# Unsplit F32 projections, and a causal mask written into PSUM by TensorE

**Trace summary.** The page is one execution under the profiler, slowest core; times in us unless marked ns, Lnnn a source line. Parts: engine busy times, 40 slices in busy tenths (PEclk is TensorE's granted clock), DMA queues, the critical chain, the costliest instruction groups (busy, mean ns, idle before and its releaser), DMA issues.

```text
span 385.8 us, 9903 instructions
## 1 busy us (share of the span) xinstructions
PE 344.1 (89%) x3498; PEld 257.3 (67%) x3498; DVE 319.1 (83%) x1372; ACT 222.1 (58%) x352; POOL 191.7 (50%) x220
## 2 busy tenths in 40 slices
PE   7698899998989789999898898998988989887784
PEld 7354465447465568788787787787877878775553
DVE  6768787885725887999999999999999999999832
ACT  0885666764544274665574665745756556464741
POOL 2221541234132154564855846748558476585575
PEclk9999999999999998999999999999999999998988
DMA  7986734660727132624617437256173362441002
GB/s 250 342 280 164 217 116 129 143 225 1 260 69 274 56 124 100 219 68 157 221 53 225 139 112 245 78 175 194 54 249 118 134 216 83 147 145 49 31 30 82
DMA packets 46553, 57.59 MB, mean 149 GB/s; under 512 B 2664, under 2 KB 39080, under 8 KB 46504
## 3 DMA queue, kind: packets, MB, share of 16 engines
q1 hardware_dynamic: 46504, 56.96, 45.6%
HBM read 16.78 MB, written 12.58 MB: 76 GB/s over the span
## 4 chain that ended last, share of the span: by engine, by line
PE 57%; DVE 31%; ACT 5%; issue 3%; POOL 1%; DMA 1%; POOLq 0%; DVEq 0%; ACTq 0%
DVE masked L475 13%; PE ps L721 12%; PE ps L794 8%; PE ps L709 7%; PE ps L757 7%; PE ps L775 6%; DVE qk_part L456 4%; PE ps L689 4%; PE ps L682 4%; DVE act L437 4%; DVE o_norm L492 3%; PE ps L811 3%; PE ps L658 2%; DVE xn L484 2%; PE ps L728 2%
## 5 line engine op out<-in xcount | busy, mean ns | idle before, releaser
L475 DVE CUSTOM_DVE_ANT_0 masked<-ps,causal 128x256 bf16<-128x256 f32 (+1 forms) x512 | 147.4, 350 | 10.5 <-PE ps L757 8.8
L596 ACT ACTIVATE arena<-ps 128x1024 f32<-128x1024 f32 x96 | 98.5, 1026 | 81.5 <-PE ps L775 81.4
L332 POOL TENSOR_SCALAR_AFFINE_SELECT arena<-arena 128x512 f32<-128x512 f32 (+1 forms) x96 | 74.2, 793 | 74.3 <-ACT arena L596 74.2
L757 PE MATMUL ps<-stack 63*128 63x256 f32 (+1 forms) x512 | 49.1, 290 | 15.6 <-DVE row_max L475 15.6
L775 PE MATMUL ps<-stack 64*128 64x256 f32 (+1 forms) x512 | 52.6, 305 | 4.4 <-ACT arena L596 4.4
L721 PE MATMUL ps<-xs,wq_part 128*128 128x256 f32 x384 | 53.2, 289 | 2.1 <-DVE wq_part L428 0.7
L437 DVE TENSOR_TENSOR act<-ps,gate 128x512 fp8e4<-128x512 f32 x64 | 43.1, 687 | 14.4 <-ACT gate L545 12.8
L794 PE MATMUL ps<-arena,v_aug 128*32 128x256 f32 (+1 forms) x1024 | 50.4, 339 | 0.9 <-DVE xn L484 0.9
L757 PEld LDWEIGHTS ps<-stack 63*128 63x128 f32 x512 | 36.8, 189 | 21.5 <-DVE row_max L475 16.7
L721 PEld LDWEIGHTS ps<-xs,wq_part 128*128 128x128 f32 x384 | 48.5, 192 | 3.6 <-DVE wq_part L428 1.0
L775 PEld LDWEIGHTS ps<-stack 64*128 64x128 f32 x512 | 36.7, 189 | 17.9 <-issue 7.3
(11 more groups left out here) (53 smaller groups left out, 437.6 us busy)
## 6 DMA issues: line engine op xcount, KB each, us to landing
stack<-qk_part SPq DMA_DIRECT2D x96, 256.0 KB, 2.8
xt_store<-xt_part SPq DMA_DIRECT2D x16, 512.0 KB, 4.3
xs<-xt_store SPq DMA_DIRECT2D x16, 512.0 KB, 4.5
out_dram<-w_raw SPq DMA_DIRECT2D x16, 256.0 KB, 4.2
xres<-in_L_attn_x_dram SPq DMA_DIRECT2D x7, 512.0 KB, 6.5
arena<-in_L_ffn_w_gating_dram SPq DMA_DIRECT2D x2, 1024.0 KB, 8.5
stack<-zeros SPq DMA_DIRECT2D x4, 512.0 KB, 7.5
arena<-in_L_ffn_w_linear_dram SPq DMA_DIRECT2D x1, 1024.0 KB, 12.5
```

Of the source, the lines that this page charges most:

```text
L332: nc.gpsimd.affine_select(diag, diag, pattern=[[0, 1024 // width], [1, P]], compare_op=ALU.is_ge, fill=0.0, base=0, channel_multiplier=-1) ...
L475: last = nc.vector.tensor_tensor_reduce(masked[:, place, i * width:(i + 1) * width], max_ps[:, place, i * width:(i + 1) * width], causal[: ...
L596: nc.scalar.activation(arena[:, n, :, :], exp_ps, ACT.Exp).then_inc(exp_done, 1)
L757: last = nc.tensor.matmul(max_ps[:, (2 * unit + u) % 3, i * width:(i + 1) * width], st[rows, j0 + i, 0, qt * P:(qt + 1) * P], st[rows, j0 ...
```

**Timings so far.**

| | before |
|---|---|
| device time, median of 2 runs | 389.97 us (388.31 to 391.63) |
| profiled execution: its time, its span | 387.48 us, 385.8 us |
| TensorE matmul busy | 344.1 us, 89% of the span |
| TensorE weight load busy | 257.3 us, 67% |
| VectorE busy | 319.1 us, 83% |
| ScalarE busy | 222.1 us, 58% |
| GpSimd busy | 191.7 us, 50% |
| DMA packets, bytes | 46,553, 57.59 MB |
| mean granted TensorE clock | 0.983 of full speed |

**Task.**

```python
xn = _layernorm(x, axis=-1)
x = x + _L0_attn_ref(xn, w_qkv, w_out) + _L0_ffn_ref(xn, w_gating, w_linear)

def _L0_attn_ref(x, w_qkv, w_out):          # HEADS = 16, HEAD_DIM = 16, NEG = -1e10
    qkv = (x @ w_qkv).reshape(b, s, 3, HEADS, HEAD_DIM)
    q, k, v = (qkv[:, :, 0], qkv[:, :, 1], qkv[:, :, 2])
    scores = jnp.einsum('bqhd,bkhd->bhqk', q / sqrt(HEAD_DIM), k)
    causal_mask = jnp.arange(s)[:, None] >= jnp.arange(s)[None, :]
    attn = softmax(jnp.where(causal_mask[None, None], scores, NEG), axis=-1)
    return jnp.einsum('bhqk,bkhd->bqhd', attn, v).reshape(b, s, HIDDEN) @ w_out

def _L0_ffn_ref(x, w_gating, w_linear):     # every product takes E4M3 operands
    return _qdot(gelu(_qdot(x, w_gating[0])) * _qdot(x, w_gating[1]), w_linear)
```

**Change tried.** The rounded and remainder parts of `x`, of the weights and of the attention's output go, with the instructions that made them; each product is a single matmul on F32 operands, and the transposed activations in DRAM shrink to half. The causal mask is no longer added by VectorE. Four BF16 matmuls of a 64-row selector with a triangular tile write it into the PSUM banks, the scores accumulate on it, and further mask rows of the stack cover the rest. VectorE takes the row maxima of a whole bank with one reduction. GpSimd makes the new constants ahead of the FFN. The queries and keys remain split.

```diff
-    xt_store = nc.dram_tensor("xt_store", (B, P, 2 * KD, S), F32, kind="Internal").ap()
+    xt_store = nc.dram_tensor("xt_store", (B, P, KD, S), F32, kind="Internal").ap()
...
-        wq_part = sb("wq_part", [P, 2, KD, 4 * D], F32R)
+        wq = sb("wq", [P, KD, 4 * D], F32)
-        xt_part = sb("xt_part", [P, 2, KD, C], F32R)
+        xt = sb("xt", [P, KD, C], F32)
...
-        xs = [sb(f"xs{i}", [P, 2, KD, S], F32R) for i in range(2)]
+        pick = sb("pick", [P, 2, P], BF16)
+        above = sb("above", [P, P // 2], BF16)
+        xs = [sb(f"xs{i}", [P, KD, S], F32) for i in range(2)]
...
# GpSimd
+            def make_masks():
+                for i in range(2):
+                    for half in range(2):
+                        part = pick[:, i, 64 * i:64 * i + 64]
+                        link(nc.gpsimd.affine_select(part, part, pattern=[[1, 64]], compare_op=ALU.not_equal, fill=1.0,
+                                                     base=64 * half, channel_multiplier=-1))
+                for half in range(2):
+                    part = above[64 * half:64 * half + 64, :]
+                    last = nc.gpsimd.affine_select(part, part, pattern=[[-1, 64]], compare_op=ALU.is_ge,
+                                                   fill=MASKED, base=0, channel_multiplier=1)
+                    link(last)
+                nc.gpsimd.memset(v_aug[2][:, :, :, :], 1.0).then_inc(v_ones, 1)
+                link(nc.gpsimd.memset(spare[:, :, :], 0.0))
+                for u in range(2):
+                    for row, side, first, many, value in ((0, 0, 0, 64, MASKED), (0, 1, 64, 64, 1.0), (1, 0, P, 64, MASKED),
+                                                          (1, 1, P + 64, 64, 1.0), (DH - 1, 1, 0, S, 1.0)):
+                        part = spare[:, side, first:first + many]
+                        last = nc.gpsimd.affine_select(part, part, pattern=[[0, many]], compare_op=ALU.not_equal, fill=value,
+                                                       base=-(DH * u + row), channel_multiplier=1)
...
-            def split_ot(b, c):
...
# VectorE
-            def split_xt(c):
...
-            def split_wq(i):
...
             def find_max(b, n):
...
-                    for i in range(heads):
-                        col = PAIRS * (n // 3) + 4 * u + j0 % 4 + i
-                        last = nc.vector.tensor_tensor_reduce(
-                            masked[:, place, i * width:(i + 1) * width], max_ps[:, place, i * width:(i + 1) * width],
-                            causal[:, 1 - qt:2, :].rearrange("p a k -> p (a k)"), 1.0, -3e38,
-                            ALU.add, ALU.max, row_max[:, b % 2, qt, col:col + 1])
-                    last.then_inc(max_done, 1)
+                    col = PAIRS * (n // 3) + 4 * u + j0 % 4
+                    nc.vector.tensor_reduce(row_max[:, b % 2, qt, col:col + heads],
+                                            max_ps[:, place, :].rearrange("p (h k) -> p h k", k=width),
+                                            axis=AXIS_X, op=ALU.max).then_inc(max_done, 1)
...
# ScalarE
-            def round_ot(b, c):
...
# TensorE
             def project_qk(b, u):
...
-                    for i, (a, z, kt) in enumerate(TERMS):
-                        last = nc.tensor.matmul(misc[:, 1, s * S:(s + 1) * S], wq_part[:, a, kt, col:col + P],
-                                                xs[b % 2][:, z, kt, :], start=(i == 0), stop=(i == len(TERMS) - 1))
+                    for kt in range(KD):
+                        last = nc.tensor.matmul(misc[:, 1, s * S:(s + 1) * S], wq[:, kt, col:col + P],
+                                                xs[b % 2][:, kt, :], start=(kt == 0), stop=(kt == KD - 1))
...
             def max_scores(b, n):
...
+                if 2 * unit - 1 >= 1:
+                    pe.wait_ge(max_done, 2 * unit - 1)
+                for i in range(2):
+                    for u in range(2):
+                        rows = slice(64 * u, 64 * u + 64)
+                        first = width - P + 64 * i
+                        nc.tensor.matmul(max_ps[:, (2 * unit + u) % 3, :].rearrange("p (h k) -> p h k", k=width)[:, :, first:first + 64],
+                                         pick[rows, i, :], above[rows, :].unsqueeze(1).broadcast_to([64, heads, 64]),
+                                         start=(i == 0), stop=False, skip_group_check=True)
+                if n % 3 == 0:
+                    pe.wait_ge(stacked[n // 3], 48 * (b + 1))
                 for i in range(heads):
                     for u in range(2):
...
-                                                start=True, stop=True)
+                                                start=False, stop=(i == heads - 1), skip_group_check=True)
...
             def project_out(b, c):
-                pe.wait_ge(ot_lo, 2 * b + c + 1)
+                pe.wait_ge(ot_ready, 2 * b + c + 1)
                 for t in range(QT):
-                    for i, (a, z) in enumerate(((0, 0), (0, 1), (1, 0))):
-                        last = nc.tensor.matmul(misc[:, 0, t * D:(t + 1) * D], ot_part[:, z, c, t * P:(t + 1) * P],
-                                                wq_part[:, a, c, 3 * D:4 * D], start=(c == t == i == 0), stop=(c == 1 and i == 2),
-                                                skip_group_check=True)
+                    last = nc.tensor.matmul(misc[:, 0, t * D:(t + 1) * D], ot[:, b % 2, c, t * P:(t + 1) * P],
+                                            wq[:, c, 3 * D:4 * D], start=(c == t == 0), stop=(c == 1),
+                                            skip_group_check=True)
```

More of the change, by code:

```diff
@@ L86, in attention_ffn @@
         ident = sb("ident", [P, P], F32)
-        zeros = sb("zeros", [2 * DH, S], F32)
-        causal = sb("causal", [P, QT, P], BF16)
-        masked = sb("masked", [P, 3, 512], BF16)
-        xs = [sb(f"xs{i}", [P, 2, KD, S], F32R) for i in range(2)]
+        spare = sb("spare", [2 * DH, 2, S], F32)
+        pick = sb("pick", [P, 2, P], BF16)
+        above = sb("above", [P, P // 2], BF16)
+        xs = [sb(f"xs{i}", [P, KD, S], F32) for i in range(2)]
         qk_part = sb("qk_part", [P, 2, 4, S], F32R)
@@ L98, in attention_ffn @@
         o_by_q = xn[:, 0:2, :].rearrange("p t s -> p (t s)")
-        ot_raw = xn[:, 2:4, :]
         o_norm = sb("o_norm", [P, S], F32)
-        ot_part = xt_part[:, :, :, 0:S]
+        ot = xt[:, :, :].rearrange("p k (i s) -> p i k s", i=2)
         ps = ctx.enter_context(nc.psum_tensor("ps", [P, 8, 512], F32))
@@ L113, in attention_ffn @@
         wg_cast = [sem(f"wg_cast{i}") for i in range(2)]
-        wl_cast, wq_scaled, wq_hi_done, wq_split = sem("wl_cast"), sem("wq_scaled"), sem("wq_hi_done"), sem("wq_split")
+        wl_cast, wq_scaled, wq_done = sem("wl_cast"), sem("wq_scaled"), sem("wq_done")
         const_step, consts = sem("const_step"), sem("consts")
         stats_step, stats_done, eps_added, rstd_done, xn_done = sem("stats_step"), sem("stats_done"), sem("eps_added"), sem("rstd_done"), sem("xn_done")
-        xt_ready, xt_hi, x8_done, xt_lo, xt_stored = sem("xt_ready"), sem("xt_hi"), sem("x8_done"), sem("xt_lo"), sem("xt_stored")
+        xt_ready, x8_done, xt_done, xt_stored = sem("xt_ready"), sem("x8_done"), sem("xt_done"), sem("xt_stored")
         gate_ready, up_ready, gelu_done, act_done = sem("gate_ready"), sem("up_ready"), sem("gelu_done"), sem("act_done")
@@ L123, in attention_ffn @@
         qk_lo = [sem(f"qk_lo{i}") for i in range(2)]
-        v_ones, stack_zero, stack_ones = sem("v_ones"), sem("stack_zero"), sem("stack_ones")
+        v_ones, spare_made, stack_spare = sem("v_ones"), sem("spare_made"), sem("stack_spare")
         v_ready, v_done = sem("v_ready"), sem("v_done")
@@ L135, in attention_ffn @@
         den_done, o_norm_done = sem("den_done"), sem("o_norm_done")
-        ot_ready, ot_hi, ot_lo, ot_used = sem("ot_ready"), sem("ot_hi"), sem("ot_lo"), sem("ot_used")
+        ot_ready, ot_used = sem("ot_ready"), sem("ot_used")
         y_copied, y_done = sem("y_copied"), sem("y_done")
@@ L189, in store_xt @@
             def store_xt(c):
-                sp.wait_ge(xt_lo, KD * (c + 1))
+                sp.wait_ge(xt_done, KD * (c + 1))
                 for i in range(C // S):
                     sp.dma_start(xt_store[bass.ds(c * (C // S) + i, 1)].rearrange("b p k s -> (b p) k s"),
-                                 xt_part[:, :, :, i * S:(i + 1) * S].rearrange("p a k s -> p (a k) s").bitcast(F32)
-                                 ).then_inc(xt_stored, 16)
+                                 xt[:, :, i * S:(i + 1) * S]).then_inc(xt_stored, 16)
             store_xt(0)
@@ L204, in _ @@
                 if c == 1:
[L205 to L212, removed]
+                    sp.wait_ge(spare_made, 1)
+                sp.dma_start(stack[c - 1][3:P:4, :, :, :].rearrange("p j a s -> p j (a s)").bitcast(F32),
+                             spare[:, :, :].rearrange("p a s -> p (a s)").unsqueeze(1).broadcast_to([2 * DH, PAIRS, 2 * S])
```

(75 more changed lines are left out.)

**Estimate beforehand.** The prediction took TensorE's work to bound the attention: 14.56 us plus 1.2 for projections and 1.5 for masks, about 17.3 a batch. It lost 27 us over 16 batches, gave back 7, and forecast 410 us, range 393 to 426.

**Effect.** Change in run time: +2.9%.

The changed kernel takes 402.63 us (399.37 to 403.56, 11 runs) against 390.17 us (388.31 to 393.83, 10 runs): a ratio of 1.029, 95% interval 1.025 to 1.034. It is slower by 12.5 us. Its profiled execution took 398.56 us, with a span of 396.8 us and a mean granted TensorE clock of 0.997, against 0.983 before. That clock hides part of what the change costs: among runs with a mean of 0.982, two of the kernel before took 389.42 and 389.64 us and three of the changed kernel 403.32 to 403.56, about 13.9 us apart.

What follows compares the result with a forecast made beforehand.

Steps and rivals of the forecast that it cites:

- TensorE is a floor just under the period, so what is added to it counts.: Attention: TensorE's own work, about 14.56 us of a 15.57 us batch, nearly sets the period, so additions to it count.
- the 8.5 that the prediction allowed: VectorE in the attention: twelve row-maximum reductions of 512 PSUM columns take 8.5 us or less; VectorE no longer sets the pace.
- Four F32 matmuls cost 1.9 us, three F32R products of them about 1.6.: Attention projections: F32 costs 1.9 us each against 1.6 for twelve F32R matmuls; with `project_out`, 1.2 us more together.
- The rival, by which F32 costs half of this and the kernel drops to 372 us: `times_v` column tiles not side by side: projections about 1 us, TensorE near 14, kernel about 372 us; faster 0.11.
- Masks at 0.25 us a unit, 1.5 us a batch.: TensorE in the attention: four mask matmuls a unit, estimated at 0.25 us, six units a batch, 1.5 us.
- 1.7 us a batch, over all 16 batches.: Attention: TensorE at about 17.3 us a batch exceeds the period by 1.7, a loss of 27 us over 16 batches.
- 7 us given back by the FFN stage and the tail.: FFN stage loses `split_xt` and the weight splits, the tail two roundings: 7 us given back.

**Why the prediction was right, and where its sizes were off.**

The prediction said 410 us for the changed kernel; it took 402.63. The main cause of the measured 12.5 us: in the filled attention pipeline TensorE's own work sets the period (the time of one batch) once VectorE is relieved, and the change adds 2.00 us a batch to it, 14.56 to 16.56, while it can win back only the 1.01 us for which TensorE waited on row maxima. The period rose from 15.57 to 16.56 us.

The two parts tried alone show it. With the F32 projections alone TensorE works 15.70 us a batch, with the masks and plain maxima alone 15.35, neither with a wait. The additions, 1.14 and 0.79, make 1.93 of the 2.00 found together. The times of the parts don't add up, 4.0 us more (394.13) and 4.0 us less (386.12, each against a median of 390.09) but 12.5 us more together, since the same 1.01 us of waiting is gone in each part alone and it can be had once only: ten of the eleven batches in which the pipeline is filled had that wait, about 10 us in all.

- *TensorE is a floor just under the period, so what is added to it counts.* Right: from 250 to 280 us the changed kernel shows TensorE busy 30.00 us of 30 and VectorE 22.15; twelve reductions of 0.685 us make 8.2 a batch, under the 8.5 that the prediction allowed. With the mask matmuls taken out of the changed kernel the period fell to 15.57 us and the time to 387.35 us; with the q, k and v projections in single F32R products it fell to 13.38 us and 354.08.
- *Four F32 matmuls cost 1.9 us, three F32R products of them about 1.6.* Right: 1.82 us for q and k, 1.93 for v, and 0.96 for half an output projection, as predicted; 1.14 us more a batch against 1.2 predicted. The rival, by which F32 costs half of this and the kernel drops to 372 us, fell with these times. The Trainium skill, page "FP8 and Floating Point Precision", section "TensorE Precision Notes", says that a true FP32 product takes four passes through the array. The trace agrees: 1024 columns in 1.82 us at a granted clock of 1.00, the 2.4 GHz level, are 4.3 cycles a column, while two FP8 matmuls of the FFN pass their 1024 columns in 0.43 us, one cycle a column.
- *Masks at 0.25 us a unit, 1.5 us a batch.* This is the term that was mis-sized most within the batch. Four mask matmuls take 0.10 us before two heads and 0.15 before four, about 0.7 us a batch by themselves, and they slow the score matmuls behind them: alone they added 0.79 us, and taken out of the changed kernel they gave back 0.99. The estimate was scaled from score matmuls in F32R with 256 columns each, four of which took 0.43 us in a group that TensorE had waited for (in the middle of other work such groups take 0.32 to 0.35); the BF16 masks move 128 or 256 columns and proved much cheaper.
- *1.7 us a batch, over all 16 batches.* The excess of the period was 0.99 us a batch. Eleven batches of the filled pipeline lost 11.74 us, the first of them 2.03, because it had no wait to give back. Ahead of them another 2.60 us were lost, so the batches that fill the pipeline pay as well. The end gained 3.34 us, but most of that is the clock: from 350 to 370 us the profiled execution of before was granted 0.83 and the changed kernel 1.00, and two groups of `times_v` on the chain that ended last took 2.29 and 2.71 us there, where such a group takes 1.44 at full clock. Runs of the two kernels with the same mean granted clock, 0.982, differ by about 13.9 us and not by 12.5, which fits this. So the count of 16 was not the main error; the 1.7 was.
- *7 us given back by the FFN stage and the tail.* Too much. In the first 125 us, the FFN, VectorE fell from 86.97 to 71.91, but the attention's first scores, or the masks ahead of them, came only 0.63 us earlier (124.96 against 125.59). The rows of that stretch suggest why: the kernel before had TensorE busy for most of it, 110.63 us, and the changed kernel 111.47; no run tried it. Of the 3.34 us at the end, 2.12 are the two slow groups alone.

The rows follow. First that of the FFN and that of the end in the kernel before, then that of the end in the changed kernel, with the columns stretch, its length, TensorE, weight load, VectorE, ScalarE, GpSimd, clock, DMA share, GB/s; last the slow groups of `times_v` on the timeline of the kernel before, each with the group behind it:

```profile
0.00:125.00 125.00, 110.63 (x674) 67.82 (x675) 86.97 (x192) 73.41 (x131) 36.19 (x47) 1.00 0.61 190
...
350.00:370.00 20.00, 15.96 (x187) 11.31 (x188) 15.93 (x79) 10.95 (x16) 12.32 (x15) 0.83 0.06 17
```

```profile
350.00:370.00 20.00, 18.40 (x254) 13.71 (x254) 17.03 (x31) 11.53 (x15) 11.46 (x14) 1.00 0.28 95
```

```profile
353.97 2.36 PE L794 MATMUL ps<-arena,v_aug 128*32 128x256 f32 x32
356.26 0.66 PE L775 MATMUL ps<-stack 64*128 64x128 f32 x8
...
365.94 2.79 PE L794 MATMUL ps<-arena,v_aug 128*32 128x256 f32 x32
368.65 1.01 PE L775 MATMUL ps<-stack 64*128 64x128 f32 x8
```

So the direction and the mechanism held. The forecast was 20 us against 12.5. Its 1.7 us a batch was 0.7 too much, which over 16 batches is 11 us, most of it the masks at up to twice their size. Partly offset against that is the give-back of 7 us, of which 0.63 came in the FFN and, apart from the two slow groups, 1.22 at the end. That the two errors have opposite signs brought the forecast nearer than its terms were.

**What to carry to other kernels.**

Where two engines are both nearly full, moving work from one to the other gains, in each period, no more than the wait that the receiver still had: find that wait on the timeline (here 1.01 us of 15.57) and weigh it against the work moved (0.79) before anything else is added to the same engine. A matmul count is no measure of TensorE's work: four F32 matmuls took 1.82 us where twelve F32R ones took 1.50 to 1.60. Where two profiled executions differ at one end, compare their granted clock there before the change is credited with it (here 0.83 against 1.00).

**What the runs showed of the hardware.**

A cast of VectorE in SBUF stretched when an addition of GpSimd in SBUF had begun before it. In the kernel before, the addition first occurs at 186.23 us. In the filled batch ahead of it the cast of 128 x 512 took 0.39 us and TensorE had no wait; in the next batch the cast began 0.10 us behind the addition, took 1.47 us, and TensorE waited 1.00, as the timelines of the three engines show:

```profile
171.81 0.39 DVE L456 CAST qk_part<-w_raw 128x512 fp32r<-128x512 f32 x1
...
186.33 1.47 DVE L456 CAST qk_part<-w_raw 128x512 fp32r<-128x512 f32 x1
...
186.23 1.29 POOL L342 TENSOR_TENSOR w_raw<-w_raw,xres 128x512 f32<-128x512 f32 x1
...
188.69 0.50 PE L757 MATMUL ps<-stack 63*128 63x256 f32 x4 [1.00 <-DVE row_max L475]
```

The long cast stands ahead of the maxima that TensorE then waited for.

In these rows it depends on which of the two began first. With the F32 projections alone the cast began 0.64 us behind the addition and took 0.92, and as in the kernel before it ended 0.28 us behind the addition's end:

```profile
253.32 0.92 DVE L423 CAST qk_part<-w_raw 128x512 fp32r<-128x512 f32 x1
...
252.68 1.28 POOL L334 TENSOR_TENSOR w_raw<-w_raw,xres 128x512 f32<-128x512 f32 x1
```

With the masks and plain maxima alone the cast began 0.08 us ahead of the addition; no cast was stretched, and the addition took 1.46 us instead:

```profile
263.89 0.40 DVE L476 CAST qk_part<-w_raw 128x512 fp32r<-128x512 f32 x1
...
263.97 1.46 POOL L362 TENSOR_TENSOR w_raw<-w_raw,xres 128x512 f32<-128x512 f32 x1
```

This is the list of the casts with the masks and plain maxima alone (duration in ns: least, median, most):

```profile
L476 DVE CAST qk_part<-w_raw x32: 383/418/427, 95.5 to 340.6; 128x512 fp32r<-128x512 f32 x32
```

The Trainium skill, page "SBUF — State Buffer", section "Who interferes with whom", states of VectorE and GpSimd: "only the shared port pair causes contention, and it's an exclusive lock." The 1.47 us cast beside the 1.29 us addition fits that, and so do the other two kernels. No run here took the addition alone away, so that the wait of 1.01 us comes from the stretched cast is read from the traces and not shown by a run.

A short group of matmuls also took longer for each: four F32R matmuls of 256 columns took 0.72 to 0.75 us, 0.18 to 0.19 each, six 0.82 to 0.91, and twelve 1.50 to 1.60, 0.13 each. Why is not shown.
